# A four-layer kernel: weight folds of two attentions moved into the routing stages, and their queries made inside the attention's opening

## The chip, the cores and the metric

The program runs on one core of one Trainium2 chip, in one launch. The metric is the device time of that launch in microseconds, the median of several runs. A profile is one further execution, taken by the hardware profiler.

## What is computed

Four layers run over x (16 sequences of 56 tokens, 256 wide: T = 896 tokens, NT = 7 tiles of 128) with a context of 16 x 1500 x 64. Each layer adds an attention and a feed-forward to x, each behind a layernorm. The attention of layers 1 and 3 and the routing of layer 1 are, cut to what matters (layer 0's attention turns its queries too, its routing takes 4 of 32 experts by a sigmoid, adds up pairs of experts into a second set of weights, and has no capacity):

```
q_hk  = (h @ Wq.T).reshape(b, s, H, K)                  # H = 16, K = 128
q_big = einsum('bshk,hkq->bshq', q_hk, w_kc_q)          # D_CQ = 192
q_r   = einsum('bshq,hqr->bhsr', q_big, W_qr)           # R = 64
k_r   = einsum('bld,hdr->bhlr', rope(kv), W_kr)         # D_C = 64
attn  = softmax(einsum('bhsr,bhlr->bhsl', q_r, k_r))
ctx_c = einsum('bhsl,bld->bhsd', attn, rope(kv))
out   = einsum('bhsd,hkd->bshk', ctx_c, w_kc_kv).reshape(b, s, H * K) @ Wo.T

probs  = softmax(x @ gate_w)                            # 32 experts
w, sel = top_k(probs, 8);  w = w / w.sum()              # pairs over an expert's capacity are dropped
y      = sum over chosen e of w * ((silu(x @ w_gate[e]) * (x @ w_up[e])) @ w_down[e])
```

## The kernel before

The kernel is a row of blocks. In a block each engine has its own list of instructions in the order of the code, engines wait for each other by semaphores that count, and at a block's end each engine waits for all. Products that need full precision are made of a high and a low part: A x is Ah xh + Ah xl + Al xh.

The attention of layers 1 and 3 doesn't multiply the tokens by the four weight matrices of the reference one after the other. It multiplies the weights first. `fold_mla` makes, head by head, a key fold F = W_qr W_kr (64 rows of contraction, 32 matmuls, L213), an output fold Bt of w_kc_kv and Wo (16 matmuls, L219), a latent fold G of w_kc_q and F (32, L226) and a query fold of Wq and G (32, L234), whose result ScalarE casts to Ah (`fold_high`, L159) and VectorE takes the rest of to Al (`fold_low`, L167). VectorE copies F, Bt and G out of PSUM. The norm of the layer (`Norm`, L86 to L105) stands at the head of this block. Then `layernorm` (L112) turns the normed tokens (L149, 14 transposes) and splits them into xh and xl, and `queries` (L325) makes the queries of two heads at a time: 8 groups of 12 matmuls (L358), copied out by ScalarE and VectorE in turn, while SP loads the first keys.

`attend` (L796) runs over 16 batches of 16 heads x 56 tokens against 1500 keys. Before the exact scores of a batch it takes the largest score of each row from rounded queries and keys: 24 pieces (`piece`, matmul L918, on 64 rows of one half of the array), each reduced by VectorE (L1057), with two PSUM buffers between, then one reduction over all pieces (L1061), and `rows` (L929), which brings these maxima into the form that the scores subtract. For batch 0 the pieces stand alone; those of a later batch lie between the scores (L943 to L952) and values (L963) of the batch before. `project` (L1123) multiplies by Bt and adds to x.

The feed-forwards of layers 0 and 1 begin with four or five blocks: `layernorm` (plain and split copies), `route` (L1341: three small loads, logits L1379, VectorE's chain of small steps from L1411 to L1444, in layer 1 also the count of each expert's tokens L1385 and L1389), `choice_rows` (L1458: seven transposes L1469, two copies L1475, a store to memory that SP waits for; twice in layer 0), and then `experts` (L1487), whose first loads are at L1558.

The fold weights (7.34 MB a layer) are loaded by SP: those of layer 1 between the experts' weights of layer 0, those of layer 3 in a block of layer 2's feed-forward (L188 is the line of the issues). The functions that the diff touches follow.

Of the kernel before, what the change touches and what calls it, by code (L numbers as in the profile page):

```python
# [182 lines left out]
def load_fold_weights(K, ins, layer, weights, sp, k):  # L183

    loaded = K.count(f"fold_loaded{layer}")
    for name in FOLD_LOADS[k]:
        dims = " ".join("abcd"[:len(weights[name].shape) - 1])
        sp.dma_start(weights[name][:].rearrange(f"p {dims} -> p ({dims})"), ins[f"{name}{layer}"]).then_inc(loaded.sem, 16)  # L188


def fold_mla(K, layer, weights):


    nc = K.nc
    loaded, made, kept = K.count(f"fold_loaded{layer}"), K.count("fold_made"), K.count("fold_kept")
    high = K.count("fold_high")
    with ExitStack() as ctx:
        sb, ps = arrays_of(nc, ctx, f"fold{layer}")
        wqr, wkr, kckv, wo, kcq, wq = (weights[name] for name in ("wqr", "wkr", "kckv", "wo", "kcq", "wq"))
        F = sb("F", [CQ, H, 2, DC])  # L200
        G = sb("G", [128, H, DC])
        bank = ps("bank", [128, 8, 512])
        norm = Norm(K, ctx)
        n_groups = 16
        with nc.Block() as block:
            @block.tensor
            def _(pe):
                pe.wait_ge(loaded.sem, loaded.at(96))
                for g in range(4):
                    for h in range(4 * g, 4 * g + 4):  # L210
                        for z in range(2):
                            at = (h % 4) * 128 + z * 64
                            last = nc.tensor.matmul(bank[0:CQ, g, at:at + 64], wqr[:, h, z * CQ:(z + 1) * CQ], wkr[:, h, :],  # L213
                                                    start=True, stop=True)
                    last.then_inc(made.sem, 1)
                for g in range(4):
                    for h in range(4 * g, 4 * g + 4):
# [43 lines left out]
        norm.end()  # L261
    high.base += 4
    loaded.base += 96
    made.base += n_groups
    kept.base += n_groups


# [2035 lines left out]
```

## Time and profile before

| what | us |
| --- | --- |
| median of 3 runs (2745.31 to 2745.7) | 2745.4 |
| the profiled execution's own time | 2752.03 |
| its span | 2750.2 |
| TensorE busy (14855 matmul records) | 2438.1 (89%) |
| VectorE busy | 1675.3 (61%) |
| ScalarE busy | 936.2 (34%) |
| GpSimd busy | 1473.4 (54%) |

The profile's page gives an average over stages with different limits. The change touches the routing of layer 0 (from 651), the opening of layer 1's attention (from 1021), the routing of layer 1 (from 1555) and the opening of layer 3's attention (from 2119), four stretches of some 40 to 90 us. What a stretch is worth is read from its own rows. In a row of the timeline, PE is TensorE's matmuls and PEld its weight loads; a matmul in 32 bits has two or more records; the bracket at the end is the engine's idle time before the row and what ended it. The clock is the granted clock of TensorE, 1.00 being 2.4 GHz.

### The profile page before, as it was taken

The numbers are of one execution on the slowest core, as the hardware profiler recorded it, in microseconds if no ns is written. First come the engines' busy times: TensorE is split into PE (matmuls) and PEld (weight loads), VectorE is DVE, ScalarE is ACT, GpSimd is POOL, SyncE is SP. The second block draws the span as 40 slices with busy tenths as digits, with TensorE's granted clock in tenths as the row PEclk, the third lists the DMA queues.
The fourth block names the chain that finished last, engine by engine and source line by source line (L and its number), as shares of the span: only waits on it lengthen the run. The fifth ranks groups of instructions, "written<-read, shape, count | busy, mean of one in ns | idle before, by whom it ended". The sixth has DMA issues, their size and how long they took to land. (4 is left out here: it accounts for less than half of the span.)

```text
span 2750.2 us, 42515 instructions
## 1 busy us (share of the span) xinstructions
PE 2438.1 (89%) x14855; PEld 1688.5 (61%) x14855; DVE 1675.3 (61%) x2659; ACT 936.2 (34%) x1271; POOL 1473.4 (54%) x857
## 2 busy tenths in 40 slices
PE   5979999995898999999999678878778899999954
PEld 5645555554798987555555567766545755555542
DVE  6856777753232333677775259964576367777547
ACT  2214444441332321344444123312221144444412
POOL 2737888890454540688889124421100079888900
PEclk9979999996899997899999789976889689999977
DMA  7553434410852413344432143200030333444210
GB/s 249 197 138 89 111 89 114 112 34 6 204 135 79 146 43 79 73 96 117 106 90 67 50 118 103 79 10 17 3 105 1 79 85 93 109 114 97 53 46 14
DMA packets 111948, 244.10 MB, mean 89 GB/s; under 512 B 45655, under 2 KB 69191, under 8 KB 110881
## 3 DMA queue, kind: packets, MB, share of 16 engines
q1 hardware_dynamic: 111840, 242.67, 34.3%
q8 instruction: 68, 1.11, 0.2%
q14 instruction: 40, 0.32, 0.0%
HBM read 222.99 MB, written 19.64 MB: 88 GB/s over the span
## 5 line engine op out<-in xcount | busy, mean ns | idle before, releaser
L1057 DVE TENSOR_REDUCE at_mx<-at_pm 112x1 f32<-112x500 f32 x1152 | 722.7, 668 | 264.2 <-PE at_pm L918 261.9
L897 POOL TENSOR_TENSOR at_pp<-at_p 125x896 f32<-125x896 f32 x288 | 631.4, 2193 | 206.9 <-ACT at_p L1040 206.8
L1040 ACT ACTIVATE at_p<-at_sc 125x896 f32<-125x896 f32 x576 | 497.9, 915 | 633.2 <-PE at_sc L952 633.0
L963 PE MATMUL at_cx<-at_p,keys_v 125*64 125x448 f32 x2304 | 495.7, 552 | 0.0
L904 POOL TENSOR_TENSOR at_pp<-at_pp 125x896 f32<-125x896 f32 x192 | 405.8, 2114 | 11.5
L918 PE MATMUL at_pm<-keys_kr,at_qr 64*112 64x500 f32 x1152 | 307.2, 465 | 25.0 <-DVE at_mx L1057 11.3
L918 PEld LDWEIGHTS at_pm<-keys_kr,at_qr 64*112 64x112 f32 x1152 | 147.0, 178 | 232.1 <-DVE at_mx L1057 169.9
L963 PEld LDWEIGHTS at_cx<-at_p,keys_v 125*64 125x64 f32 x2304 | 140.2, 136 | 209.1 <-issue 170.1
L943 PE MATMUL at_sc<-at_qh,keys_kh 64*125 64x448 f32 x1152 | 221.5, 370 | 0.0
L952 PE MATMUL at_sc<-at_shift,at_pick 64*125 64x448 f32 x1152 | 219.7, 367 | 0.0
L947 PE MATMUL at_sc<-at_qh,keys_kl 64*125 64x448 f32 x1152 | 218.9, 366 | 0.0
L945 PE MATMUL at_sc<-at_ql,keys_kh 64*125 64x448 f32 x1152 | 218.9, 366 | 0.0
L1079 DVE RECIPROCAL at_rden<-at_cs 128x168 f32<-128x168 f32 x144 | 153.4, 1072 | 66.7 <-ACT at_cs L1027 66.7
L874 POOL MEMSET at_shift<- 128x896 f32 x3 | 2.5, 844 | 313.1 <-POOLq L333 306.6
L945 PEld LDWEIGHTS at_sc<-at_ql,keys_kh 64*125 64x125 f32 x1152 | 113.5, 185 | 15.5
L943 PEld LDWEIGHTS at_sc<-at_qh,keys_kh 64*125 64x125 f32 x1152 | 112.2, 185 | 17.0 <-ACT at_p L1040 8.5
L1142 PE MATMUL pr_bank<-Bt,cT 128*128 128x256 f32 x448 | 108.5, 409 | 15.8 <-PEq L853 15.0
L952 PEld LDWEIGHTS at_sc<-at_shift,at_pick 64*125 64x125 f32 x1152 | 113.8, 184 | 13.6 <-DVE at_shift L1069 0.9
L947 PEld LDWEIGHTS at_sc<-at_qh,keys_kl 64*125 64x125 f32 x1152 | 113.6, 185 | 9.5
L1667 DVE TENSOR_TENSOR ex0l_sg<-ex0l_sg,ex0l_cx 128x896 f32<-128x896 f32 x24 | 30.6, 1273 | 136.0 <-ACT ex0l_sg L1624 136.0
L1142 PEld LDWEIGHTS pr_bank<-Bt,cT 128*128 128x128 f32 x448 | 92.5, 207 | 33.9 <-issue 19.4
L1653 POOL TENSOR_TENSOR ex_al<-ex_a,ex_ah 128x896 fp32r<-128x896 f32 x24 | 51.6, 2152 | 110.8 <-ACT ex_ah L1628 110.8
(352 smaller groups left out, 4236.4 us busy)
## 6 DMA issues: line engine op xcount, KB each, us to landing
keys_kr<-keys_turned_high SPq DMA_DIRECT2D x96, 375.0 KB, 8.7
keys_kh<-keys_turned_high SPq DMA_DIRECT2D x96, 375.0 KB, 5.1
keys_kl<-keys_turned_low SPq DMA_DIRECT2D x96, 375.0 KB, 7.3
keys_v<-keys_roped SPq DMA_DIRECT2D x48, 375.0 KB
ex0s_cx<-choice SPq DMA_DIRECT2D x16, 448.0 KB, 4.7
keys_turned_high<-fq_th SPq DMA_DIRECT2D x8, 750.0 KB, 3.3
keys_turned_low<-fq_tl SPq DMA_DIRECT2D x8, 750.0 KB, 5.0
ex0l_cx<-choice SPq DMA_DIRECT2D x16, 336.0 KB, 5.2
```

Of the source, the lines that this page charges most:

```text
L897: nc.gpsimd.tensor_tensor(pp[:, slot, :, :], p[:, 2 * i % SLOTS, :, :], p[:, (2 * i + 1) % SLOTS, :, :], ALU.add).then_inc(paired.sem, 1)
L904: nc.gpsimd.tensor_tensor(pp[:, g, :, :], pp[:, g, :, :], pp[:, slot, :, :], ALU.add).then_inc(summed.sem, 1)
L918: nc.tensor.matmul(pm[0:PW, m % 2, 0:MW], qr[half, u, a * PW:(a + 1) * PW], kr[half, u, n * MW:(n + 1) * MW], start=True, stop=True).then_ ...
L943: nc.tensor.matmul(sc[0:KP, c % 2, z, 0:W], kh[half, u, part], qh[half, u, :], start=True, stop=False)
L945: nc.tensor.matmul(sc[0:KP, c % 2, z, 0:W], kh[half, u, part], ql[half, u, :], start=False, stop=False)
L947: nc.tensor.matmul(sc[0:KP, c % 2, z, 0:W], kl[half, u, part], qh[half, u, :], start=False, stop=False)
L952: last = nc.tensor.matmul(sc[0:KP, c % 2, z, 0:W], pick[half, :], shift[half, u, :], start=False, stop=True)
L963: last = nc.tensor.matmul(cx[64 * z:64 * z + 64, 0, 0:W], v[:, u, c, :], p[:, c % SLOTS, z, :], start=c == 0, stop=c == KC - 1)
L1040: nc.scalar.activation(p[:, c % SLOTS, :, :], sc[0:KP, c % 2, :, 0:W], ACT.Exp).then_inc(exped.sem, 1)
L1057: nc.vector.tensor_reduce(mx3[:, u, at:at + 1], pm[0:PW, m % 2, 0:MW], AX.X, ALU.max).then_inc(maxread.sem, 1)
L1079: nc.vector.reciprocal(rden[:, PARTS[n]], cs[:, u, 1, PARTS[n]]).then_inc(recip.sem, 1)
L1142: last = nc.tensor.matmul(bank[:, t % 4, 0:D], K.cT[:, a, t * 128:(t + 1) * 128], K.Bt[:, a, :], start=a == 0, stop=a == H // 2 - 1)
```

## The change

`fold_mla` is gone, and `choose` takes the place of `layernorm`, `route` and `choice_rows` in layers 0 and 1. It does in one block the norm, the routing, the transposed choice and the folds of the attention after (of layer 1 in layer 0, of layer 3 in layer 1); Ah, Al and Bt stay on chip (`next_fold`) until then. The weights wqr and wkr are packed on 128 rows, two heads one below the other, and the key folds alternate the halves. The two sets of choices of layer 0 are one tensor of 48 columns, turned and copied once. F, G and Bt are copied by ScalarE. SP issues the fold weights at the start of the project of the layer, the key fold's two first, with a count of their own. `attend` makes the queries of layers 1 and 3 itself.

TensorE at the feed-forward of layer 0; before (ro_lg are the logits, cw_f and cws_f the choices):

```order
L149 MATMUL ln_7_tp<-identity,x_normed 128x128 x14
L122 UNCONDITIONAL_BRANCH
L1374 UNCONDITIONAL_BRANCH
L1379 MATMUL ro_lg<-ro_gw,x_normed_turned 128x32 x14
L1365 UNCONDITIONAL_BRANCH
L1466 UNCONDITIONAL_BRANCH
L1469 MATMUL cr_tp<-identity,cw_f 32x128 x7
L1465 UNCONDITIONAL_BRANCH
L1466 UNCONDITIONAL_BRANCH
L1469 MATMUL cr_tp<-identity,cws_f 16x128 x7
L1465 UNCONDITIONAL_BRANCH
L1571 UNCONDITIONAL_BRANCH
```

After (ro_bank holds the folds, ro_cwx both choices):

```order
L1388 UNCONDITIONAL_BRANCH
L1397 MATMUL ro_bank<-fold_wkr,fold_wqr 96x64 x32
L1438 MATMUL ro_bank<-identity,x_normed 128x128 x14
L1446 MATMUL ro_lg<-ro_gw,x_normed_turned 128x32 x14
L1408 MATMUL ro_bank<-ro_F,fold_kcq 128x64 x32
L1417 MATMUL ro_bank<-fold_wo,fold_kckv 64x256 x16
L1467 MATMUL ro_ct<-identity,ro_cwx 48x128 x7
L1427 MATMUL ro_bank<-ro_G,fold_wq 128x64 x32
L1374 UNCONDITIONAL_BRANCH
```

Three blocks' ends are gone. The key fold stands ahead of the transposes, the latent and the output fold between the logits and the transposes of the choice, the query fold behind them. In layer 1 the counts and half of the query fold stand between the output fold and the transposes of the choice.

TensorE at the opening of layer 1's attention, first the head of it, before (fold_bank are the folds, ln_21_tp the transposes, q_bank the queries):

```order
L213 MATMUL fold_bank<-fold_wkr,fold_wqr 96x64 x32
L219 MATMUL fold_bank<-fold_wo,fold_kckv 64x256 x16
L226 MATMUL fold_bank<-fold_F,fold_kcq 128x64 x32
L234 MATMUL fold_bank<-fold_G,fold_wq 128x64 x32
L205 UNCONDITIONAL_BRANCH
L143 UNCONDITIONAL_BRANCH
L149 MATMUL ln_21_tp<-identity,x_normed 128x128 x14
L122 UNCONDITIONAL_BRANCH
```

This block of folds, with the blocks behind it up to the first query, isn't there after. The end of the opening, before (at_pm are the pieces):

```order
L358 MATMUL q_bank<-xh,Ah 128x448 x2
L358 MATMUL q_bank<-xl,Ah 128x448 x2
L358 MATMUL q_bank<-xh,Al 128x448 x2
L333 UNCONDITIONAL_BRANCH
L907 UNCONDITIONAL_BRANCH
L918 MATMUL at_pm<-keys_kr,at_qr 112x500 x24
L929 MATMUL at_sc<-identity,at_mx 4x56 x4
```

The end of the opening, after:

```order
L921 MATMUL at_sc<-xh,next_Al 128x448
L921 MATMUL at_sc<-xh,next_Ah 128x448
L921 MATMUL at_sc<-xl,next_Ah 128x448
L921 MATMUL at_sc<-xh,next_Al 128x448
L855 MATMUL at_pm<-keys_kr,at_qr 112x500 x9
L866 MATMUL at_sc<-identity,at_mx 4x56 x4
```

The 24 pieces stood in a row behind all queries. After, three stand behind each of queries 2 to 6, and nine behind the last.

The diff, cut to its core:

```diff
-FOLD_LOADS = (("wqr", "wkr"), ("kckv", "wo"), ("kcq",), ("wq",))
+FOLD_LOADS = ("wqr", "wkr", "kcq", "kckv", "wo", "wq")
...
-    shapes = (("wqr", [DC, H, 2 * CQ]), ("wkr", [DC, H, DC]), ("kckv", [128, H, DC]), ("wo", [128, H, D]),
+    shapes = (("wqr", [128, H // 2, 2 * CQ]), ("wkr", [128, H // 2, DC]), ("kckv", [128, H, DC]), ("wo", [128, H, D]),
...
-def fold_mla(K, layer, weights):
...
-def attend(K, layer, qT, keys, loaded_first):
+def attend(K, layer, qT, keys, make_queries):
...
-                if not loaded_first:
-                    keys.load_first(sp)
+                keys.load_first(sp)
...
+                def query(a):
+                    if a >= 2:
+                        pe.wait_ge(qkept.sem, qkept.at(a - 1))
+                    for n in range(2):
+                        for k, (c, w, x) in enumerate((c, w, x) for c in range(2) for w, x in ((K.Ah, K.xh), (K.Ah, K.xl), (K.Al, K.xh))):
+                            last = nc.tensor.matmul(sc[:, a % 2, n, 0:HN], w[:, a, c, :, :].rearrange("p z d -> p (z d)"),
+                                                    x[:, c, n * HN:(n + 1) * HN], start=k == 0, stop=k == 5)
+                    last.then_inc(qmade.sem, 1)
...
+                    pe.wait_ge(xlow.sem, xlow.at(XB))
+                    pe.wait_ge(cleared.sem, cleared.at(1))
+                    for a in range(NA):
+                        query(a)
+                        if a >= 2:
+                            for m in range(NM * (a - 2), NM * (a - 1)):
+                                piece(0, 0, 0, m)
+                    for m in range(NM * (NA - 2), MP):
+                        piece(0, 0, 0, m)
...
+                    for a in range(NA):
+                        act.wait_ge(qmade.sem, qmade.at(a + 1))
+                        nc.scalar.copy(qr[:, 0, a * S:(a + 1) * S], sc[:, a % 2, 0, 0:S])
+                        nc.scalar.copy(qT[:, a, :].rearrange("p (n s) -> p n s", n=2), sc[:, a % 2, :, 0:HN]).then_inc(qkept.sem, 1)
...
-def route(K, ins, layer, top_k, cw, cws, capacity, ahead=None):
+def choose(K, ins, layer, top_k, weights, capacity=None, small=False, ahead=None):
...
+                def key_fold(g):
+                    for i in range(4):
+                        for z in range(2):
+                            for y in range(2):
+                                half, at = slice(64 * y, 64 * y + 64), (2 * i + z) * DC
+                                last = nc.tensor.matmul(bank[0:CQ, 2 * g + y, at:at + DC], wqr[half, 4 * g + i, z * CQ:(z + 1) * CQ],
+                                                        wkr[half, 4 * g + i, :], start=True, stop=True)
+                    last.then_inc(folded.sem, 1)
...
+                pe.wait_ge(first.sem, first.at(32))
+                for g in range(2):
+                    key_fold(g)
+                pe.wait_ge(kept.sem, kept.at(4))
...
+                for g in range(4):
+                    latent_fold(g)
+                for g in range(4):
+                    output_fold(g)
+                if capacity:
+                    pe.wait_ge(counted.sem, counted.at(1))
...
+                for g in range(SOON):
+                    query_fold(g)
+                pe.wait_ge(chosen.sem, chosen.at(1))
...
+                for g in range(SOON, 4):
+                    query_fold(g)
...
-            @block.sync
-            def _(sp):
-                for part in range(4):
-                    load_fold_weights(K, ins, 3, K.fold_weights, sp, part)
...
+                    project(K, {0: lambda sp: load_fold_weights(K, ins, 1, K.fold_weights, sp), 1: lambda sp: load_fold_weights(K, ins, 3, K.fold_weights, sp),
+                                3: lambda sp: load_ternary_weights(K, ins, sp)}.get(layer))
```

`latent_fold`, `output_fold` and `query_fold` hold the same matmuls as L226, L219 and L234. SOON is 2 in layer 1 and 0 in layer 0. The three small loads of the routing (L1368 to L1370) now stand at the head of the whole block, and SP stores the choices as soon as they are copied.

## Rows read from the trace of the kernel before

**Rows 1.** Stretches: range, length, busy PE PEld DVE ACT POOL, clock, DMA share, GB/s.

```profile
651.20:689.20 38.00, 12.75 (x56) 10.55 (x56) 16.74 (x55) 9.46 (x23) 0.00 (x0) 0.52 0.05 12
...
1555.80:1597.20 41.40, 21.02 (x93) 19.50 (x93) 16.18 (x56) 8.17 (x20) 0.00 (x0) 0.52 0.26 86
...
1066.40:1087.50 21.10, 19.70 (x96) 17.95 (x96) 4.37 (x4) 3.63 (x4) 0.00 (x0) 1.00 0.97 202
```

**Rows 2.** TensorE in layer 1's folds: start, us, line, tile<-inputs, count, idle before.

```profile
1021.51 10.46 PE L213 MATMUL fold_bank<-fold_wkr,fold_wqr 64*96 64x64 f32 x64 [2.76 <-PEq L1548]
...
1037.10 9.48 PE L226 MATMUL fold_bank<-fold_F,fold_kcq 96*128 96x64 f32 x64
...
1046.37 13.86 PE L234 MATMUL fold_bank<-fold_G,fold_wq 128*128 128x64 f32 x64
```

**Rows 3.** VectorE at the first maximum of layer 1, same columns.

```profile
1088.77 18.05 DVE L1057 TENSOR_REDUCE at_mx<-at_pm 112x1 f32<-112x500 f32 x24 [0.96 <-PE at_pm L918]
...
1106.86 0.18 DVE L1061 TENSOR_REDUCE at_mx<-at_mx 112x8 f32<-112x24 f32 x1
```

**Rows 4.** Opening of layer 3: TensorE's first folds, VectorE's last maximum.

```profile
2119.32 6.31 PE L213 MATMUL fold_bank<-fold_wkr,fold_wqr 64*96 64x64 f32 x64 [0.78 <-PEq L1820]
...
2125.57 6.27 PE L219 MATMUL fold_bank<-fold_wo,fold_kckv 128*64 128x256 f32 x32
...
2202.77 0.18 DVE L1061 TENSOR_REDUCE at_mx<-at_mx 112x8 f32<-112x24 f32 x1
```

**Rows 5.** Stretches, as in rows 1: layer 1's folds, layer 3's queries, attention's loop.

```profile
1037.10:1041.90 4.80, 4.80 (x45) 4.80 (x44) 1.54 (x3) 0.00 (x0) 0.00 (x0) 1.00 0.00 0
...
1046.40:1060.20 13.80, 13.80 (x65) 13.64 (x64) 2.69 (x7) 1.75 (x3) 0.00 (x0) 0.50 0.00 1
...
2160.20:2164.80 4.60, 4.60 (x13) 4.08 (x14) 0.00 (x0) 0.00 (x0) 0.00 (x0) 0.50 0.80 185
...
600.00:612.00 12.00, 12.00 (x88) 6.66 (x86) 4.39 (x4) 6.72 (x9) 11.76 (x7) 1.00 0.01 1
```

**Rows 6.** Routing of layer 0: VectorE's norm, TensorE, SP's first expert load.

```profile
651.28 2.39 DVE L90 BATCH_NORM_STATS2 norm_st<-x_stream 128x6 f32<-128x256 f32 x7 [0.32 <-PEq L1130]
...
655.47 3.26 PE L149 MATMUL ln_tp<-identity,x_normed 128*128 128x128 f32 x14 [4.96 <-DVE x_normed L100]
...
663.99 6.18 PE L1379 MATMUL ro_lg<-ro_gw,x_normed_turned 128*128 128x32 f32 x28 [5.26 <-DMA ro_before<-in_before]
...
680.34 1.65 PE L1469 MATMUL cr_tp<-identity,cw_f 128*32 128x128 f32 x7 [10.16 <-PEq L1365]
...
689.24 0.96 SPq L1558 DMA_DIRECT2D ex0l_w<-in_Wg  x2
```

**Rows 7.** Routing of layer 1: norm, capacity counts (row, stretch), first expert load.

```profile
1555.89 2.39 DVE L90 BATCH_NORM_STATS2 norm_st<-x_stream 128x6 f32<-128x256 f32 x7 [0.32 <-PEq L1130]
...
1581.45 1.12 PE L1385 MATMUL ro_cum<-ro_sel,ro_before 128*128 128x224 f32 x2 [6.60 <-DVEq L1437]
...
1581.40:1591.50 10.10, 9.92 (x44) 9.71 (x44) 1.39 (x5) 0.00 (x0) 0.00 (x0) 0.50 0.00 0
...
1597.27 0.92 SPq L1558 DMA_DIRECT2D ex_w<-in_Wg  x2
```

**Rows 8.** Attention's loop: score pairs on two halves, one weight load for values.

```profile
1505.07 0.36 PE L945 MATMUL at_sc<-at_ql,keys_kh 64*125 64x448 f32 x2
...
1505.27 0.37 PE L947 MATMUL at_sc<-at_qh,keys_kl 64*125 64x448 f32 x2
...
601.09 0.20 PEld L963 LDWEIGHTS at_cx<-at_p,keys_v 125*64 125x64 f32 x4 [0.31 <-issue]
```

**Rows 9.** Layer 3's project; its fold loads: queue, last issue, us to landing.

```profile
2623.89 27.04 PE L1142 MATMUL pr_bank<-Bt,cT 128*128 128x256 f32 x112 [4.98 <-PEq L853]
...
q1 hardware_dynamic: 704, 7.34, 66.2%
...
fold_wq<-in_wq SPq DMA_DIRECT2D x1, 2048.0 KB, 22.7
```

More of the change, by code:

```diff
@@ L268, in fold_mha @@
+        sp.dma_start(weights[name][:].rearrange(f"p {dims} -> p ({dims})"), ins[f"{name}{layer}"]).then_inc((first if name in FOLD_LOADS[:2] else rest).sem, 16)
 def fold_mha(K, ins):
@@ L1338, in attend_causal @@
         c.base += n
-def route(K, ins, layer, top_k, cw, cws, capacity, ahead=None):
+def choose(K, ins, layer, top_k, weights, capacity=None, small=False, ahead=None):
     nc = K.nc
     loaded, scored, shifted, exped = (K.count(f"ro_{n}") for n in ("loaded", "scored", "shifted", "exped"))
-    chain, counted = K.count("ro_chain"), K.count("ro_counted")
+    chain, counted, chosen = K.count("ro_chain"), K.count("ro_counted"), K.count("ro_chosen")
+    xturned, xcopied, xlow = (K.count(f"ln_{n}") for n in ("turned", "copied", "lowed"))
+    folded, kept, high, low = (K.count(f"fold_{n}") for n in ("made", "kept", "high", "low"))
+    first, rest = K.count("fold_first"), K.count("fold_rest")
+    turned, copied, stored = K.count("cr_turned"), K.count("cr_copied"), K.count("cr_stored")
     W = NT * E
+    EX = E + E // 2 if small else E
+    XB = (NT + 1) // 2
+    SOON = 2 if capacity else 0
     links = [0]
@@ new lines, in latent_fold @@
+                def latent_fold(g):
+                    if g == 0:
+                        pe.wait_ge(rest.sem, rest.at(64))
+                        pe.wait_ge(xlow.sem, xlow.at(XB))
+                    for h in range(4 * g, 4 * g + 4):
+                        for z in range(2):
+                            last = nc.tensor.matmul(bank[:, g, (h % 4) * DC:(h % 4 + 1) * DC], kcq[:, h, z, :], F[:, h, z, :],
+                                                    start=z == 0, stop=z == 1)
+                    last.then_inc(folded.sem, 1)
@@ L1447, in _ @@
                     link(nc.vector.tensor_scalar(keep[:, :, :].rearrange("p t e -> p (t e)"), cum[:, 0:W], float(capacity), None, ALU.is_lt))
-                    link(nc.vector.tensor_tensor(cw[:, :, :], cw[:, :, :], keep[:, :, :], ALU.mult))
+                    link(nc.vector.tensor_tensor(cw, cw, keep[:, :, :], ALU.mult))
+                dve.nop().then_inc(chosen.sem, 1)
+                for g in range(4):
+                    dve.wait_ge(high.sem, high.at(g + 1))
+                    fold_low(nc, K, g, bank[:, g, :]).then_inc(low.sem, 1)
+        norm.end()
     loaded.base += 48
@@ L2217, in feed_forward @@
                         ffn_fp8(K, gT, uT, dT)
+                        K.fp8.close()
                     else:
```

339 lines of the change are left out of this document (181 added, 158 removed).

## The prediction

> **What bounds the kernel now.** I read the busy time by stretch first, then the order of TensorE and VectorE in the attention's opening of layer 1, then the two routing stages, and last the project stage, where the weights are now fetched. In the routing of layer 0 TensorE is busy 12.75 us out of 38.00, in that of layer 1 21.02 out of 41.40, at a mean granted clock of 0.52 [rows 1]: VectorE's chain of small steps and the waits between blocks set the end there, and TensorE has room. In the opening of layer 1's attention it is the other way round. From 1021.51, where the norm and the first fold begin, to the end of the first maximum at 1106.86 four stages stand one behind the other [rows 2, 3]: the weight folds [rows 2], the transposes, the queries (21.10 us, TensorE busy 19.70 at clock 1.00) [rows 1] and the 24 pieces of the first maximum, which VectorE sets: 18.05 us for 24 reductions, 0.75 each [rows 3]. No batch's score can start before that last maximum, so every microsecond of this opening is a microsecond of the kernel. Layer 3 does the same from 2119.32 to 2202.77 [rows 4]. The change takes the folds out of both openings, puts them beside the routing, and lays the pieces between the queries. So the sum has four terms: two openings that shrink and two routing stages that grow.
>
> **Opening of layer 1, after.** Removed are the fold block and its four groups of matmuls, the layernorm block and the queries block, with their ends of block. What is left is a chain: norm, transposes, split, queries, last pieces. The norm and the transposes stand alone in the routing of layer 0: norm from 651.28, transposes to 655.47 + 3.26 = 658.73 [rows 6], so 7.45 us after the norm's start. ScalarE's last high part, VectorE's last low part and the clearing of a row follow, about 1.3 us by estimate, which gives query 0 at 1021.51 + 8.75 = 1030.3. A query of two heads is 12 matmuls; 96 took 19.70 us [rows 1], 2.46 a query, and the eight are the same instructions: 19.6 us. Behind queries 2 to 6 three pieces each stand on the same engine, behind query 7 three and the last six, nine in a row. A piece waits for the maximum two before it; the pause of 2.46 us at each query lets VectorE catch up, so that a group costs two matmuls at once and one that waits for a reduction: 1.5 us by estimate, two of the 0.75 periods of rows 3. Five groups take 7.5 us, the last nine 9 x 0.75 = 6.7 us. Together 19.6 + 7.5 + 6.7 = 33.8. TensorE comes out of a stage with pauses, so the first queries run slower: in layer 3 the first 4.6 us of the queries were granted 0.50 [rows 5], which cost half of that at most; I take 1.2 of 0 to 2.3. The last maximum then stands at 1030.3 + 33.8 + 1.2 = 1065.3, against 1106.84: a saving of 41.6 us.
>
> **Opening of layer 3.** The same steps from the norm's start at 2119.32 give 2119.32 + 8.75 + 33.8 + 1.2 = 2163.1. Before it was 2202.77 [rows 4], since there the key fold took 6.31 [rows 4] for layer 1's 10.46 [rows 2]: a saving of 39.7 us.
>
> **What this moves on other engines.** The copies of the queries were shared by ScalarE and VectorE and now stand on ScalarE alone. A query of 2.46 us on TensorE leaves room for one, and two buffers keep TensorE from waiting. The first key loads stood on SP's queue in the queries block and now stand at the attention's start; their first need is the first piece, after query 2, some 16 us later: nothing.
>
> **Routing of layer 0, after.** The block begins with 32 key-fold matmuls, whose inputs are on chip by then (below). They stand in the norm's 4.2 us, where TensorE has nothing to do, and alternate the two halves of the rows. On two halves two matmuls run together: in attention pairs of 448 columns, one on each half, start 0.20 us behind each other [rows 8], the distance at which single ones on all rows start in the queries (19.70 / 96) [rows 1]. So by layer 3's row they take 6.31 / 2 = 3.2 us, and ScalarE copies F behind the square root. As the transposes use the same banks they wait for these copies: they start at about 657.0 instead of 655.47, a delay of 1.5 us (estimate). Transposes 3.26 and logits 6.18 [rows 6] follow without the block end and the load of three small tables that stood between them before, so the logits end at about 666.5 instead of 670.2. Then come the latent fold and the output fold, before the transposes of the choice and the query fold. Of folds of 64 columns I price both kinds by L234, 64 records in 13.86 us [rows 2] at a granted clock of 0.50 [rows 5]; for the latent fold the lower bound is its own row, 9.48 [rows 2], which had the upper level for half of its time. I take 13.86, since the routing's logits leave the clock at the lower level. The output fold took 6.27 in layer 3 [rows 4]. So: 666.5 + 13.9 + 6.3 = 686.7. By then VectorE's chain, which ended 10.16 us behind the logits [rows 6], is long done. Seven transposes for both kinds of experts take 1.65 [rows 6]; the second set, its copies and its store are gone. Then the query fold, 13.9, and the last casts and the end of the block, about 1.9: 704.2. The store of the choice has 16 us of cover. Behind the output fold the clock was at the upper level in layer 1: 45 records in 4.80 us at 1.00, then the lower level again, with 65 in 13.80 us [rows 5]. That is twice the rate, so 4.8 us at it save 4.8: 699.4. Before, the experts began at 689.24 [rows 6]. Cost: 10.1 us.
>
> **Routing of layer 1, after.** The same up to the end of the logits, 15.2 us behind the norm's start at 1555.89 [rows 7]: 1571.1. Folds 13.9 and 6.3, the counts of the capacity (10.10 us for the 44 records at 0.50 [rows 7]), half of the query fold, seven transposes and the other half: 10.1 + 13.9 + 1.65, then 1.8 for the end, less the 4.8 of the upper level: 1571.1 + 20.2 + 25.7 + 1.8 - 4.8 = 1614.0. Before it was 1597.27 [rows 7]. Cost: 16.7 us. The wait for the counts' input is new in place; the folds ahead of it last 20.2 us and the chain up to it 6.6, so it costs nothing, and half of the query fold covers VectorE's last steps behind the counts.
>
> **Loads.** The 7.34 MB of fold weights leave the first experts of layer 0 and the fp8 stage, and are issued on SP at the start of the project of layers 0 and 1. SP issues nothing else there. In layer 3 the project already carries the loads of the ternary weights, and its 112 records of matmuls stand in one row of 27.04 us without a gap [rows 9]. Before, the last fold load landed 22.7 us after its issue [rows 9]; the key fold's two tensors go first now, and the project lasts 27 us. So the key folds find their weights, and the latent fold comes 15 us later still. Cost: nothing. That the experts' first weights share the queue with fewer loads is a gain that I do not count.
>
> **Sum.** -41.6 - 39.7 + 10.1 + 16.7 = -54.5 us. The profiled execution took 2752.03 (span 2750.2), 6.6 above the median of the timed runs, 2745.4; the difference between them lies in no stage that changes, so I take the forecast from the median: 2745.4 - 54.5 = 2690.9, said as 2690.
>
> One row speaks for a price that this sum leaves out. Where attention goes from matmuls on half of the rows to matmuls on all rows the weight load waits 0.31 us with nothing to wait for [rows 8], 0.1 more than the usual distance. In the new opening queries (all rows) and pieces (half of them) alternate, twelve changes each. The Trainium skill says in "TensorEngine Tiling (Array Packing)", section "Key Properties", that a change of the tiling mode drains the engine, which speaks against such an interleaving. By it the sum would be 2 x 12 x 0.1 = 2.4 us worse, 2693; by the queries' rows alone it stays 2690.
>
> **Rivals.**
> 1. The clock goes up for the folds. The routing block has no ends of blocks any more and TensorE works through it, so the folds may run at the upper level for longer than 4.8 us. The latent fold then takes 9.48 or less and the query fold some 8 instead of 9; the two stages together give back 10 to 20 us: 2670 to 2680. Against it: L234 was at 0.50 for all of its 13.8 us though it ran without a gap [rows 5], and so were the counts [rows 7].
> 2. The queues of the new block are worse than I read them. If the key folds do not pair they take 6.3 to 10.5 us [rows 2, 4], and as the transposes wait for F each routing stage is 3 to 7 us longer; if the pieces do not lie between the queries, an opening is 4 us longer (24 x 0.75 = 18 instead of 7.5 + 6.7). Together 2700 to 2714. This is also the case in which the change does only half of what it says.
> 3. The queries run at the lower clock for all of the opening, because the pieces put pauses between them: at half speed eight queries take 39 us instead of 19.6, so each opening loses some 16 us of its gain (the first 1.2 are in the sum): 2690 + 32 = 2722. For it: the pieces alone ran with pauses. Against it: in the main loop of attention TensorE waits for ScalarE in each round too, and the row there shows 1.00 [rows 5].
> 4. Slower. The fold weights are not on chip when TensorE reaches them. SP then holds nothing, but TensorE stands at the first key fold, with the norm's transposes and the logits queued behind it, and VectorE's chain and the experts behind those. The sum turns when each stage waits over 27 us, that is when 7.34 MB need about 71 us instead of the 44 at hand (project and the 15 us before the latent fold); at 82 us, 38 of them a wait twice over, the time is 2690 + 76 = 2766. Against it: the last of the six loads, issued one behind the other, had landed 22.7 us after its issue [rows 9], and in the project nothing else is beside them either.
>
> **How the numbers follow.** The forecast, 2680 to 2700, has 0.60. Rival 1 (2668 to 2680) has 0.12, rival 2 (2700 to 2714) 0.17, rival 3 (about 2722) 0.06, rival 4 (2766) 0.02, and 0.03 is left for what I do not see, half of it around no change. The range takes the forecast, all of rival 2 and the upper part of rival 1: 2673 to 2714, some 0.84. A measurement of this kernel tells about 0.2% from no change, 5.5 us: faster 0.96, same 0.01, slower 0.03.
>
> **What would show it.** In the profile after, the last maximum of the first batch should stand 43 to 45 us behind the norm's start in layers 1 and 3 (85 and 83 before); over 50 would be rival 3, with the granted clock near 0.5 in the queries. The routing of layer 0 should last some 48 us and that of layer 1 some 58 from the norm to the first load of the experts; under 45 and 50 would be rival 1, over 52 and 62 rival 2. A wait of TensorE at L1397 or L1408 that ends with a DMA would be rival 4. The attention's rounds, the experts and the project should be as long as before; if they are not, the forecast is wrong in a place that I took as untouched.

## The result

The changed kernel takes 2679.05 us (median of 4 runs, 2676.55 to 2682.17) against 2745.42 before (4 runs, 2745.31 to 2745.7): a ratio of 0.9754, 95% interval 0.9742 to 0.9767. That is 66 us less, where 55 were forecast; the time lies inside the range, 11 us below the predicted 2690 and just under the band of 2680 to 2700 that had most of the chance. The profiled execution took 2679.83, its span 2678.1, so it stands beside the median, while the one of before stood 6.6 above its own.

The page of after, its span and the busy time of each engine: TensorE works 38 us less by the records and is a greater share of a shorter span.

```profile
span 2678.1 us, 42367 instructions
## 1 busy us (share of the span) xinstructions
PE 2400.1 (90%) x14848; PEld 1661.5 (62%) x14848; DVE 1650.9 (62%) x2615; ACT 952.5 (36%) x1297; POOL 1473.0 (55%) x857
```

I cut the spans at the start of each norm, at the first expert load and at the last maximum of the opening. Each number is the difference of two starts in the timeline of the profiled execution:

| stretch | before | after | change | forecast |
| --- | --- | --- | --- | --- |
| start to the norm of layer 0's routing | 651.28 | 647.65 | -3.6 | 0 |
| routing of layer 0 | 37.96 | 43.70 | +5.7 | +10.1 |
| experts of layer 0 | 332.27 | 329.14 | -3.1 | 0 |
| opening of layer 1's attention | 85.35 | 44.57 | -40.8 | -41.6 |
| its rounds and project | 449.03 | 449.19 | +0.2 | 0 |
| routing of layer 1 | 41.38 | 52.47 | +11.1 | +16.7 |
| experts of layer 1, all of layer 2 | 522.05 | 521.26 | -0.8 | 0 |
| opening of layer 3's attention | 83.45 | 44.40 | -39.1 | -39.7 |
| the rest | 547.43 | 545.72 | -1.7 | 0 |

The four stretches that the change touches give 63.1 us and the experts of layer 0 another 3.1, together the 66 between the medians. The two openings did what was forecast. VectorE in both, after (start, us, line, count, idle before and who ended it); they answer to [rows 3, 4]:

```profile
1020.49 2.38 DVE L90 BATCH_NORM_STATS2 norm_st<-x_stream 128x6 f32<-128x256 f32 x7 [0.32 <-PEq L1640]
...
1041.74 1.93 DVE L1043 TENSOR_REDUCE at_mx<-at_pm 112x1 f32<-112x500 f32 x3 [2.34 <-PE at_pm L855]
1046.02 1.93 DVE L1043 TENSOR_REDUCE at_mx<-at_pm 112x1 f32<-112x500 f32 x3 [2.35 <-PE at_pm L855]
...
1065.06 0.18 DVE L1047 TENSOR_REDUCE at_mx<-at_mx 112x8 f32<-112x24 f32 x1
...
2087.98 2.38 DVE L90 BATCH_NORM_STATS2 norm_st<-x_stream 128x6 f32<-128x256 f32 x7 [0.32 <-PEq L1907]
...
2132.38 0.18 DVE L1047 TENSOR_REDUCE at_mx<-at_mx 112x8 f32<-112x24 f32 x1
```

The maximum is no longer one row of 24 reductions but groups of three behind a query, 4.3 us apart, and the reductions wait for TensorE (2.34 us before each group) instead of TensorE for them. From norm to last maximum: 1065.06 - 1020.49 = 44.57 us and 2132.38 - 2087.98 = 44.40.

TensorE in the routing of layer 0, after, which answers to [rows 6] and to the folds of [rows 2]:

```profile
647.65 2.94 PE L1397 MATMUL ro_bank<-fold_wkr,fold_wqr 64*96 64x64 f32 x64 [0.78 <-PEq L1120]
653.06 3.26 PE L1438 MATMUL ro_bank<-identity,x_normed 128*128 128x128 f32 x14 [2.48 <-DVE x_normed L100]
656.12 6.02 PE L1446 MATMUL ro_lg<-ro_gw,x_normed_turned 128*128 128x32 f32 x28
661.95 13.89 PE L1408 MATMUL ro_bank<-ro_F,fold_kcq 96*128 96x64 f32 x64
675.77 5.53 PE L1417 MATMUL ro_bank<-fold_wo,fold_kckv 128*64 128x256 f32 x32
681.24 0.94 PE L1467 MATMUL ro_ct<-identity,ro_cwx 128*48 128x128 f32 x7
682.02 7.65 PE L1427 MATMUL ro_bank<-ro_G,fold_wq 128*128 128x64 f32 x64
```

No wait for a DMA and none for VectorE's chain is left between L1438 and the last fold. The latent fold took its 13.89 us as forecast; the query fold, as many records, took 7.65. In layer 1 it is otherwise:

```profile
1522.70 3.21 PE L1446 MATMUL ro_lg<-ro_gw,x_normed_turned 128*128 128x32 f32 x28
1525.74 13.59 PE L1408 MATMUL ro_bank<-ro_F,fold_kcq 96*128 96x64 f32 x64
1539.27 5.57 PE L1417 MATMUL ro_bank<-fold_wo,fold_kckv 128*64 128x256 f32 x32
...
1545.25 4.77 PE L1460 MATMUL ro_cum<-ro_sel,ro_before 128*128 128x32 f32 x42
1549.86 6.98 PE L1427 MATMUL ro_bank<-ro_G,fold_wq 128*128 128x64 f32 x32
...
1558.12 6.93 PE L1427 MATMUL ro_bank<-ro_G,fold_wq 128*128 128x64 f32 x32
```

Here the logits took 3.21 us, half of layer 0's 6.02, the larger part of the counts 4.77, where the whole took 10.10 before [rows 7], and the query fold 6.98 and 6.93 for half of its records each, the lower rate. The granted clock in these stretches (range, length, then busy time of PE, PEld, DVE, ACT and POOL, the clock, DMA share, GB/s), the query fold's of layer 0 and of layer 1 in the second and third row, the queries of layer 1's opening in the last:

```profile
661.90:675.80 13.90, 13.90 (x68) 13.78 (x67) 8.30 (x25) 1.75 (x5) 0.00 (x0) 0.50 0.00 0
682.00:689.70 7.70, 7.67 (x66) 7.53 (x64) 2.27 (x6) 2.60 (x5) 0.00 (x0) 1.00 0.12 24
1549.90:1556.00 6.10, 6.10 (x32) 6.10 (x31) 1.54 (x4) 0.58 (x1) 0.00 (x0) 0.51 0.00 0
...
1036.00:1056.00 20.00, 16.16 (x71) 11.35 (x70) 9.18 (x15) 5.07 (x10) 0.00 (x0) 1.00 0.48 114
```

### The profile page after: what moved, and what is told of

The parts are those of the page before. It is cut to its first block and busy times, and to the rows that moved or that the text cites. A ratio compares the mean times of both kernels' runs of the same rounds, so it can differ in the third digit from the quotient of the medians.

```text
span 2678.1 us, 42367 instructions
## 1 busy us (share of the span) xinstructions
PE 2400.1 (90%) x14848; PEld 1661.5 (62%) x14848; DVE 1650.9 (62%) x2615; ACT 952.5 (36%) x1297; POOL 1473.0 (55%) x857
## 5 line engine op out<-in xcount | busy, mean ns | idle before, releaser
L855 PE MATMUL at_pm<-keys_kr,at_qr 64*112 64x500 f32 x1152 | 292.4, 454 | 27.3 <-DVE at_mx L1043 18.7
L855 PEld LDWEIGHTS at_pm<-keys_kr,at_qr 64*112 64x112 f32 x1152 | 141.5, 174 | 225.2 <-DVE at_mx L1043 164.1
L815 POOL TENSOR_TENSOR at_ql<-qT,at_qh 128x448 fp32r<-128x448 f32 x48 | 55.3, 1152 | 75.6 <-ACT at_qh L987 75.5
L1745 POOL TENSOR_TENSOR ex0l_al<-ex0l_a,ex0l_ah 128x896 fp32r<-128x896 f32 x24 | 51.0, 2123 | 78.2 <-ACT ex0l_ah L1720 78.2
```

Source lines behind the costliest of these rows:

```text
L855: nc.tensor.matmul(pm[0:PW, m % 2, 0:MW], qr[half, u, a * PW:(a + 1) * PW], kr[half, u, n * MW:(n + 1) * MW], start=True, stop=True).then_ ...
L1745: nc.gpsimd.tensor_tensor(al[:, v, :], a[:, v, :], ah[:, v, :].bitcast(F32), ALU.subtract).then_inc(alo.sem, 1)
```

## The experiments

Each ratio is taken against the kernel before on the same chip: its median is 2742.42 us (13 runs) for the halves apart, the pieces in a row, the loads alone and the output fold first; 2745.34 (9 runs) for the second profiles of both kernels, the folds by turns and in halves; 2744.95 (9 runs) for the late loads, the key folds on one half and the last version. The executions of one kernel lie up to 18 us apart here (2734.97 to 2752.6 for the kernel before). So where a few microseconds decide, I go by the stretches in the rows.

**The two halves of the change apart.** The folds stay in the routing; transposes and queries of layers 1 and 3 go back to blocks of their own.

```diff
...
-                        attend(K, layer, qT, Keys(K, layer, side), make_queries=layer != 0)
+                        keys = Keys(K, layer, side)
+                        if layer != 0:
+                            layernorm(K, plain=False, split=True)
+                            queries(K, qT, keys.load_first)
+                        attend(K, layer, qT, keys, make_queries=False, loaded_first=layer != 0)
```

> The changed kernel with the weight folds where the change put them, but with the transposes and the queries of layers 1 and 3 in blocks of their own ahead of the attention, as before; the norm stands in the transposes' block. It tells the two halves of the change apart. Theory (the folds' leaving is most of the gain, the merged queries a small part): an opening is 4.2 us of norm and the 44.8 that stood before between the first transpose and the last maximum, 49.0, against 44.5: 9 us in all, 2688. Rival (the merging is the larger half): 2700 and more.

Measured: 2687.6 us, ratio 0.9803 (0.9784 to 0.9822), openings of 50.26 and 50.35 us. So moving the folds is worth about 35 us in layer 1's opening (85.35 to 50.26) and 33 in layer 3's, and making the queries inside the attention another 6 in each against the first profile of the changed kernel, but 3 to 4 against its second (46.44 and 47.07), in which the first queries ran at the lower level as they did here (a step of 0.37 us from matmul to matmul).

**The pieces behind the queries instead of between them.**

```diff
                     for a in range(NA):
                         query(a)
-                        if a >= 2:
-                            for m in range(NM * (a - 2), NM * (a - 1)):
-                                piece(0, 0, 0, m)
-                    for m in range(NM * (NA - 2), MP):
+                    for m in range(MP):
                         piece(0, 0, 0, m)
```

> The changed kernel, with the 24 pieces of the first maximum behind all eight queries in both openings instead of in between; nothing else. Theory (a piece behind a query saves only what VectorE can do while TensorE is at the next query, and a change between half and all rows costs 0.1 us): 9.1 us to the first query, 8 x 2.42 for queries, 24 x 0.75 for pieces = 46.5 to 47 an opening against 44.5 measured after the change, so 4 to 5 us in all: 2683 to 2684. Rival (the changes between half and all rows drain the engine for longer, so that laying the pieces between is worth nothing): 2676 to 2680. Second rival (the pieces were hidden for the most part): 2700.

Measured: 2684.47 us, 0.9787 (0.9769 to 0.9806); openings of 47.58 and 49.99. TensorE's clock in the opening of layer 1, queries in the first row, pieces in the second:

```profile
1028.00:1048.00 20.00, 19.80 (x96) 17.90 (x96) 0.06 (x1) 7.10 (x14) 0.00 (x0) 1.00 0.79 172
1049.00:1067.00 18.00, 14.11 (x22) 5.48 (x22) 15.06 (x25) 2.63 (x4) 1.13 (x1) 0.55 0.00 1
```

The eight queries took about 20 us at 1.00 and the 24 pieces 18 at 0.55, as before. In layer 1 the first query came at the upper level, as in the first profile of the changed kernel (44.57 us), in layer 3 at the lower, as in the second (47.07). So compared, the pieces laid between cost 3 us less an opening, whatever the changes between half and all rows take included. A query with its three pieces takes 4.28 us in the changed kernel (1041.74 to 1046.02 in VectorE's rows above), of which the query is 2.4: 1.9 a group where I had put 1.5. The changed kernel's TensorE at the first such place:

```profile
1036.47 0.36 PE L921 MATMUL at_sc<-xl,next_Ah 128*128 128x448 f32 x1
1036.67 0.36 PE L921 MATMUL at_sc<-xh,next_Al 128*128 128x448 f32 x1
1036.96 0.48 PE L855 MATMUL at_pm<-keys_kr,at_qr 64*112 64x500 f32 x2
1038.21 0.48 PE L855 MATMUL at_pm<-keys_kr,at_qr 64*112 64x500 f32 x1 [0.77 <-DVE at_mx L1043]
1038.62 0.47 PE L921 MATMUL at_sc<-xh,next_Ah 128*128 128x448 f32 x1
1038.93 0.37 PE L921 MATMUL at_sc<-xl,next_Ah 128*128 128x448 f32 x1
```

The third piece waits for a reduction and starts 1.25 us behind the first. The step from the last query matmul to the first piece is 0.29 us against 0.20 between query matmuls; on the way back the first query matmul starts 0.41 behind the last piece and the second 0.31 behind the first. That is 0.1 us more at each of the eleven changes of an opening (six to the pieces, five back), about 1 us by estimate; it doesn't turn the sign. The Trainium skill says in "TensorEngine Tiling (Array Packing)", "Key Properties", that a change of the tiling mode drains the engine. The trace agrees in that a change costs something, these 0.1 us; that a drain takes them is not shown.

**The loads alone, in the kernel before.** Layer 1's fold weights at the project of layer 0, nothing else.

```diff
-                    project(K, (lambda sp: load_ternary_weights(K, ins, sp)) if layer == 3 else None)
...
+                    if layer == 0:
+                        K.fold = ExitStack()
+                        K.fold_weights = fold_weights(K, 1, K.fold)
+                    project(K, {0: fold_loads, 3: lambda sp: load_ternary_weights(K, ins, sp)}.get(layer))
...
-                            lambda sp, k: load_fold_weights(K, ins, 1, K.fold_weights, sp, k))
```

> The kernel before, with nothing changed but that the fold weights of layer 1 are issued at the start of layer 0's project instead of between the experts' weights of layer 0. After the change the stretch from the first expert load of layer 0 to the norm of layer 1's attention was 329.1 us, before it was 332.3. Theory (the fold loads stood in the queue ahead of experts' weights and held the experts up): the stretch falls by 2 to 4 us here too, the routing and the opening stay as they were, the project stays at 27.2, total 2741 to 2743. Rival (the 3 us come from something else, or from one execution to the next): the stretch stays at 332, total 2745. A second rival (fold loads beside the project cost something there): the project gets longer than 27.2 by what they cost.

Measured: 2743.16 us, ratio 1.000 (0.9984 to 1.0017), which can't tell 3 us from nothing. The stretch, from SP's first expert load to VectorE's norm, can, with the kernel before profiled once more:

```profile
685.32 0.96 SPq L1558 DMA_DIRECT2D ex0l_w<-in_Wg  x2
...
1013.49 2.38 DVE L90 BATCH_NORM_STATS2 norm_st<-x_stream 128x6 f32<-128x256 f32 x7 [0.32 <-PEq L1548]
```

> The kernel before once more, unchanged, for a second profile. In the first one the stretch from the first expert load of layer 0 to the norm of layer 1 took 332.3 us, and from layer 1's first expert load to layer 3's norm 522.1; with the fold loads of layer 1 moved alone they took 328.2 and 515.0. Theory (both differences are between executions of one program): this profile shows values anywhere from 328 to 332 and from 514 to 522. Rival (the loads held the experts up): 332 again.

These two rows are of the run with the loads moved. Measured in the second profile of before: 332.21 us, as in the first profile (332.27); with the loads moved 328.17, and in the nine profiles of other versions here in which the experts' block loads no fold weights and is otherwise unchanged, 327.8 to 329.8. VectorE's first product of the experts comes 18.2 us behind the first load in the kernel before (707.41 to 689.24), 18.9 in its second profile, 16.2 with the loads moved and 16.5 after the change. So the loads did hold the experts up, by 2.4 to 4.4 us; that is the -3.1 of the table. The other stretch, of layers 1 and 2, is 522.05 in both profiles of before and 514 to 524.6 in the others: its part in the difference is not settled by these runs.

**Late loads.** SP issues the fold weights at the head of the routing block.

```diff
+                load_fold_weights(K, ins, 2 * layer + 1, K.fold_weights, sp)
                 if ahead is not None:
                     ahead(sp)
...
-                    project(K, {0: lambda sp: load_fold_weights(K, ins, 1, K.fold_weights, sp), 1: lambda sp: load_fold_weights(K, ins, 3, K.fold_weights, sp),
-                                3: lambda sp: load_ternary_weights(K, ins, sp)}.get(layer))
+                    project(K, {3: lambda sp: load_ternary_weights(K, ins, sp)}.get(layer))
```

> The changed kernel with the fold weights issued by SP at the head of the routing blocks themselves instead of at the start of the projects before them. It measures the cover that the loads have now, and the price of the rival on the slower side. Theory (TensorE's queue is held at the first key fold, and again at the first latent fold until the last of 7.34 MB has landed, 27 us after the norm's start where the latent fold stood at 14 before): 11 to 14 us a block, 2702 to 2707; the rows show TensorE waiting at the key fold and at the latent fold with a DMA as the releaser. Rival (the routing has enough slack to hide it): 2680 to 2690.

Measured: 2705.61 us, 0.9852 (0.9831 to 0.9874). The routing takes 54.56 and 66.56 us, about 12 more in each layer, and the rows name the waits (TensorE, layer 0):

```profile
655.09 5.39 PE L1398 MATMUL ro_bank<-fold_wkr,fold_wqr 64*96 64x64 f32 x64 [8.69 <-DMA fold_wkr<-in_wkr]
...
672.81 13.92 PE L1409 MATMUL ro_bank<-ro_F,fold_kcq 96*128 96x64 f32 x64 [4.49 <-DMA fold_wq<-in_wq]
```

This is the rival on the slower side, in small: a cover lost costs 12 us a block, and the project's 27 us were that cover. Even so the kernel stays 1.5% faster than before.

**The key folds on one half after the other.**

```diff
-                    for i in range(4):
-                        for z in range(2):
-                            for y in range(2):
+                    for y in range(2):
+                        for i in range(4):
+                            for z in range(2):
```

> The changed kernel with the key folds of a group on one half of the rows first and then on the other, instead of by turns; the same matmuls. Theory (by turns two run together): 2.94 us become 5.9, the copies of F and the transposes behind them come 2 to 3 us later, 4 to 6 us in all: 2682 to 2685. Rival (the halves don't run together, 2.94 us is what 64 small matmuls take): 2.94 again, 2677 to 2680.

Measured: 2684.49 us, 0.9774 (0.9755 to 0.9793). The median is where the theory put it, but the rows don't bear it out. TensorE, layer 0:

```profile
649.33 4.76 PE L1397 MATMUL ro_bank<-fold_wkr,fold_wqr 64*96 64x64 f32 x64 [0.78 <-PEq L1120]
655.25 1.94 PE L1438 MATMUL ro_bank<-identity,x_normed 128*128 128x128 f32 x14 [1.16 <-ACT ro_F L1481]
```

The key folds took 4.76 us for 2.94, so the halves do run together, though not two for one at this clock (1.00 in both). At a granted clock of 0.50 the gain is larger: 10.46 us unpaired in the kernel before [rows 2], 5.39 paired with the late loads above. But the transposes began 5.92 us behind the block's start where they began 5.41 behind it in the changed kernel. There the row names VectorE's norm as the releaser, yet the first tile was normed by 651.71; what came last were ScalarE's copies of F, which stand behind the square root of the norm however early the folds are done, and end (653.02) just as the transposes begin (653.06). ScalarE in the changed kernel:

```profile
650.88 0.21 ACT L105 ACTIVATE norm_sd<-norm_sd 128x7 f32<-128x7 f32 x1 [1.99 <-DVE norm_sd L95]
651.00 2.02 ACT L1481 COPY ro_F<-ro_bank 96x512 f32<-96x512 f32 x4
```

So the pairing brings half a microsecond a block. The rest of the median's distance isn't in the blocks that this edit touches: the routing took 40.06 and 56.07 us here and 40.69 and 55.59 in the second profile of the changed kernel.

**The order of the folds, and the clock.** Three kernels change nothing but the order of the latent and the output fold: output first; by turns, one group of heads of each; in halves.

```diff
+    ORDER = [('O', 0), ('O', 1), ('O', 2), ('O', 3), ('L', 0), ('L', 1), ('L', 2), ('L', 3)]
...
-                for g in range(4):
-                    latent_fold(g)
-                for g in range(4):
-                    output_fold(g)
+                for j, (kind, g) in enumerate(ORDER):
...
+                    if j >= 4:
+                        pe.wait_ge(kept.sem, kept.at(j + 1))
+                    (latent_fold if kind == "L" else output_fold)(g, j)
```

> The changed kernel with the output fold ahead of the latent fold in both routing blocks; the same matmuls and copies. After the change the query fold of layer 0 ran at a granted clock of 1.00 (7.65 us for 64 records), and the counts of layer 1 did too, both behind the output fold; the latent fold ran at 0.50 (13.9). Theory (the output fold's matmuls of 256 columns raise the clock, and it falls again some microseconds later while matmuls of 64 columns run): the latent fold now has the upper level for its first 5 us and takes 9 to 10, the query fold of layer 0 falls to 13.9 and the counts of layer 1 to 9 to 10; the two balance, 2679 to 2683. Rival (what stands behind in layer 0 is at the upper level for another reason, its transposes or itself): the latent fold gains and the query fold keeps its 7.65, 2668 to 2672.

Measured: 2680.77 us, 0.9764 (0.9739 to 0.979). As the theory had it, the latent fold took 9.29 us and the query fold of layer 0 13.76 (and in layer 1 the larger part of the counts 9.01):

```profile
661.00 5.36 PE L1414 MATMUL ro_bank<-fold_wo,fold_kckv 128*64 128x256 f32 x32
666.29 9.29 PE L1406 MATMUL ro_bank<-ro_F,fold_kcq 96*128 96x64 f32 x64
...
676.87 13.76 PE L1424 MATMUL ro_bank<-ro_G,fold_wq 128*128 128x64 f32 x64
```

> The changed kernel with the latent and the output fold by turns, one group of four heads of the one, then one of the other; the same matmuls and copies. Theory (a group of the output fold, 256 columns, raises the clock, and a group of the latent fold is too short to lose it): from the first output group on all runs at 1.00; latent and output fold together take 3.5 + 10.4 / 2 + 4 = 12 to 13 us instead of 19.4, all else stays: 6 to 7 us a block, 2666 to 2668. Rival (a group alone is too little to raise the clock, or the 64-column groups between pull it down): 19.4 or more, and the query fold of layer 0 loses its upper level too (13.9 for 7.65) and the counts (10.1 for 5.4): 2680 to 2690.

Measured: 2689.57 us, 0.9792 (0.9776 to 0.9808). The theory fell: with the output fold cut into groups between groups of the latent fold, all of them ran at 0.50 for 22 us in layer 0 (and at 0.51 for 21.7 us in layer 1, where the counts behind them were at the lower level too, 9.01). And yet in layer 0 the query fold behind them was at the upper level again (0.94), with only a group of the output fold and the seven transposes ahead of it:

```profile
665.80:687.80 22.00, 22.00 (x97) 17.02 (x97) 8.29 (x25) 3.88 (x9) 0.00 (x0) 0.50 0.00 0
689.30:697.00 7.70, 7.70 (x65) 7.70 (x63) 2.27 (x6) 2.43 (x5) 0.00 (x0) 0.94 0.12 24
```

> The changed kernel with the two folds in halves: two groups of the latent fold, two of the output fold, the other two, the other two. Theory: the first half of the output fold raises the clock late or not at all (in the whole one it rose after some 3 us), so the second half of the latent fold gains at most 3.4 us a block: 2672 to 2679. Rival (half is enough, and both halves keep it up): as by turns, 2666 to 2668.

Measured: 2681.86 us, 0.9754 (0.9729 to 0.9779). The median lies above the 2672 to 2679 of the theory. The second half of the latent fold took 3.98 us for the first's 7.07 (layer 0), a gain of 3.1, but the two halves of the output fold took 3.68 and 3.48 us for 5.53 in one piece, and the counts of layer 1 took 6.60 instead of 4.77. The changed kernel on the same chip:

> The changed kernel once more, unchanged, for its time on the chip of the next two and for a second profile. Theory (the parts of a routing block are at one of the two levels of the clock each, and only the logits vary from one execution to the next, 3.2 or 6.0 us): routing of layer 0 at 41 or 44 us, of layer 1 at 52 or 55.5; the median at 2679. Rival (the first profile was a lucky one): the query fold of layer 0 at 13.9, routing of 49 us.

Measured: 2676.59 us, 0.9756 (0.9731 to 0.9781), routing 40.69 and 55.59 us. The query fold of layer 0 is 7.65 again, and the logits changed places: 3.23 in layer 0, 6.02 in layer 1. None of the three orders beats the one that the change has; the 64-column folds have the upper level for a part of their time in each, and what one gains another loses.

**A version that is faster than both.** The rows of after showed TensorE waiting 6.9 us in the experts' block for the first weights. SP now issues the gate, up and down weights of the first group of experts in the routing block, ahead of the choice.

```diff
+                if experts_first is not None:
+                    experts_first(sp)
                 if ahead is not None:
                     ahead(sp)
                 sp.wait_ge(copied.sem, copied.at(2))
...
-        w, wd = sb("w", [128, 2, 4, GR]), sb("wd", [128, 2, TG, D])
+        w, wd = have or (sb("w", [128, 2, 4, GR]), sb("wd", [128, 2, TG, D]))
...
-                        for y, rows in enumerate((gate_rows, up_rows)):
+                        for y, rows in enumerate((gate_rows, up_rows) if have is None or not early(i, 1) else ()):
```

> The changed kernel, and in both routing blocks SP also issues the weights of the first group of experts (gate, up and down), which stood at the head of the experts' block; only their choice rows are still loaded there. After the change TensorE waited 6.9 us there for the first weights to land and be split, and VectorE's first product came 16.5 us behind the first load. Theory: the first product comes 6 to 7 us earlier in layer 0 and in layer 1, 2664 to 2668. Rival (the second group's weights or the choice rows come last then): 3 us or less each, 2673 to 2679. Second rival (2 MB more beside the routing's own loads hold the fold weights or the small tables up): a routing block is longer by the wait.

Measured: 2660.47 us, 0.9682 (0.9666 to 0.9698) of before, so some 0.7% below the changed kernel. TensorE's first expert matmul and VectorE's first product in layer 0; the block begins at 695.35:

```profile
697.41 1.11 PE L1696 MATMUL ex0l_gp<-xh_f,ex0l_wh 128*128 128x448 f32 x2 [0.28 <-POOL ex0l_wl L1746]
...
703.39 1.09 DVE L1773 TENSOR_TENSOR ex0l_sg<-ex0l_sg,ex0l_cx 128x896 f32<-128x896 f32 x1 [8.31 <-DMA ex0l_cx<-choice]
```

The first product comes 8.0 us behind the block's start instead of 16.5, in layer 1 8.0 for 16.1, and what ends the wait now is the choice rows. Their loads stand at the head of the experts' block (695.35), some 8 us behind the issue of the stores that they need (687.26); no run tries them earlier. Twice 8 is most of the 16 to 19 us between the two medians and the changed kernel's 2676.6 and 2679.05. The routing stays as it was (43.7 and 52.5 us).

## Why the prediction held, step by step

- **Openings:** right within 1 us in the first profile (44.57 and 44.40 us for a forecast of 43.8), within 3.5 in the others (44.3 to 47.3 in versions that leave it as it is). A group costs 1.9 us for my 1.5, the first queries came at 1.00 at once in the first profile, and the two cancel: that is luck. In ten of the sixteen openings of these versions it took 46.0 to 47.3 us. In the changed kernel's second profile (46.44 and 47.07) the first queries ran at the lower level in both layers, 0.37 us from matmul to matmul for 0.20: a loss of 1.9 and 2.7 us where I had put 1.2 and bounded it by 2.3.
- **Key fold under the norm:** right, 2.94 us for 3.2, but by two errors that cancel: the 6.31 us that I halved ran at a mean clock of 0.88 (2119.32 to 2125.60), and pairing doesn't halve the time at 1.00 (4.76 to 2.94). The transposes begin 5.41 us behind the norm's start for 4.19 before, 1.2 us later where I had put 1.5, and unpaired folds cost 0.5 more, not the 3 to 7 of rival 2, since ScalarE's square root covers most of it.
- **Latent fold at the lower level:** right, 13.89 and 13.59 us.
- **The clock in the routing: wrong in its places.** I took 4.8 us at the upper level behind the output fold in each layer, from the row of before. In layer 1 that is what came: the counts took 5.1 us instead of 10.1 and the query fold had none of it. In layer 0 it lasted longer, through the transposes (0.8 us for 1.65) and all 7.65 us of the query fold. What I had not counted on was the upper level at the end of the output fold (5.5 us for 6.3) and, in the first profile, in layer 1's logits (3.2 for 6.2). The logits also began half a microsecond earlier than forecast. Together the routing is 4.4 us shorter than forecast in layer 0 and 5.6 in layer 1, and that is most of the 11 us by which the forecast was too high. Rival 1, the folds at the upper level, had 0.12 and a time of 2668 to 2680, where the result lies; of its two signs the 43.70 us of layer 0 came (under 45), the 52.47 of layer 1 did not (under 50). Of its folds the query fold of layer 0 ran as it says (7.65 for its 8), the latent fold in neither layer.
- **Loads:** right that the project hides them (26.86 us with them, and the last landed 21.2 us after its issue). The gain in the experts' start, which I said I didn't count, is 2.4 to 4.4 us and belonged in the sum: in SP's queue the first fold weights stood right behind the first group's loads (695.16) and ahead of the second's (696.34).
- **Base:** the profile of before stood 6.6 us above its median. Of the 72 us between the two spans some 6 lie in stretches that nothing changed (-3.6 at the start alone), and that was taken rightly out of the forecast by going from the median.
- **Queries at the lower clock:** rival 3 did not come; the queries between pieces ran at 1.00. Its price was off too: by its own figures eight queries at half speed cost 18 us an opening beyond the 1.2 in the sum, not 16, which is some 2727. In rival 4 the cover at hand, 27 and 15 us, is 42 and not 44.

## What to carry to other kernels

Work that needs only weights belongs under a stage that waits for a chain on another engine, but its price there is set by that stage's clock; price such a move by the level in the new place and let the range cover both levels. When a load leaves a queue, look at what stood behind it: here the experts' weights, and issuing the first of them a block earlier as well was worth more than any order of the folds. Lay small steps that wait for another engine between large ones that don't; here it brought 3 us an opening, although each change between half and all rows cost 0.1.

## What the runs showed that I had not expected

The same query fold, 64 records of 64 columns, took 7.65 us in layer 0 and 13.9 in layer 1, at a granted clock of 1.00 and of 0.51, in both profiles of the changed kernel; the 28 records of the logits took 3.2 or 6.0 us in the same program, from one execution to the next and from one layer to the other. What decides the level in these stretches is not settled here: behind a whole output fold what came next began at the upper level in each of the profiles shown, behind its groups by turns with the latent fold's it didn't, and yet behind those the query fold of layer 0 had the upper level all the same. One difference between the layers was left untested: in layer 0 the seven transposes of the choice stand between the output and the query fold, in layer 1 the counts do. The transposes alone don't bring the upper level, since the second half of layer 1's query fold stands right behind them and took 6.93 us at 0.50; no run exchanges the two.
